# A graph network layer: half-width products of two source blocks, a minimum from turned blanks, and masks on ScalarE

### What is the reference?

```python
h = jnp.maximum(_layernorm(x), 0.0)
for i in range(4):
    msg = jnp.concatenate([h[src], h[dst]], axis=1) @ WM + bM
    s = segment_sum(msg, dst);  mean = s / denom
    mean_sq = segment_sum(msg * msg, dst) / denom
    var = relu(mean_sq - mean * mean);  std = sqrt(var + 1e-30)
    mx = segment_max(msg, dst);  mn = segment_min(msg, dst)
    agg = concatenate([mean, mx, mn, std, var, s], axis=1)
    h_neigh = concatenate([agg, agg * amp, agg * att], axis=1)
    hu = (concatenate([h, h_neigh], axis=1) @ WU + bU) / sqrt(n)
    hm = leaky_relu(batchnorm(hu) @ Wmix + bmix, 0.01)
    h = relu(batchnorm(hm + h)) + h
return x + h
```

### Which lines change?

The maximum and the minimum both come from the values themselves now: the negatives are gone from the table, and a product has 64 output partitions instead of 128. Two neighbouring blocks go to the lower and the upper half of the partitions of one bank, in alternating matmuls; four blocks (a quad) fill a pair of banks, of which there are three. VectorE takes the maximum of a quad in one step of 2 x 482 columns. Then one more matmul for each block adds twice the blank (2^127) where a block has no edge, which turns -2^126 into +2^126, and a second VectorE step takes the minimum. At a chunk's end the two banks of each accumulator are folded, ScalarE copies the halves across the partitions, and VectorE merges them. The sums are cut into two half-width matmuls each. The multiplication of the gathered rows by their masks goes to ScalarE, column by column, into a ring of its own, and the adding follows six steps after the maximum. The blocks go in another order in memory, and the staging of the dense results for the node stage is cut in other places.

```diff
+SUM_LAG = 6
+GM_RING = 3
...
-            nc.vector.memset(blank_row[:, 0:2 * D], -HUGE)
+            nc.vector.memset(blank_row[:, 0:D], -BLANK)
+            nc.vector.tensor_scalar(flip_w[:, :], onesf[:, 0:D], ident[:, NP:NP + 1], 2.0 * BLANK, ALU.mult, ALU.mult).then_inc(S["dve_c"], 1)
...
-                    def products(k):
-                        for q in range(3):
-                            ins = nc.tensor.matmul(G[k % RING][:, 0:CH], split[0:NP + 1, ORDER[k], q, 0:2 * D], columns_of(k, NP + 1),
-                                                   start=q == 0, stop=q == 2)
+                        for k0 in steps_of(i)[::2]:
+                            for q in range(3):
+                                for k in (k0, k0 + 1):
+                                    ins = nc.tensor.matmul(pair_bank(i, k)[half(k), 0:CH], split[0:NP + 1, k, q, 0:D], columns_of(k, NP + 1),
+                                                           start=q == 0, stop=q == 2)
                         ins.then_inc(S["g_ready"], 1)
-                            ins = nc.tensor.matmul(SB[:, 0:CH], split[0:NP, ORDER[k], q, D:3 * D], columns_of(k, NP),
-                                                   start=k == 0 and q == 0, stop=k == TILES - 1 and q == 2)
+                    def flips(i):
+                        wait_at(pe, "g_top", n + i + 2)
+                        for k in steps_of(i):
+                            ins = nc.tensor.matmul(pair_bank(i, k)[half(k), 0:CH], flip_w[0:NP + 1, :], columns_of(k, NP + 1),
+                                                   start=False, stop=True, skip_group_check=True)
+                        ins.then_inc(S["g_flip"], 1)
+                    def sums(i):
+                        if i == 0:
                             wait_at(pe, "s_evac", l * NCH + c + 1)
+                        for k in steps_of(i):
+                            for q in range(3):
+                                for h in range(2):
+                                    ins = nc.tensor.matmul(SB[h * D:(h + 1) * D, 0:CH], split[0:NP, k, q, h * D:(h + 1) * D], columns_of(k, NP),
+                                                           start=k == 0 and q == 0, stop=k == TILES - 1 and q == 2)
+                    for i in range(QUADS):
+                        products(i)
+                        if i > 0:
+                            flips(i - 1)
+                            sums(i - 1)
+                    flips(QUADS - 1)
+                    sums(QUADS - 1)
...
-                        nc.vector.tensor_tensor(accM[k % 2], accM[k % 2], G[k % RING][:, 0:CH], ALU.max).then_inc(S["g_used"], 1)
+                def greatest(n, i):
+                    got, top, _ = quad(i)
+                    wait_at(dve, "g_ready", n + i + 1)
+                        nc.vector.tensor_tensor(top, top, got, ALU.max).then_inc(S["g_top"], 1)
+                def least_of(n, i):
+                    got, _, low = quad(i)
+                    wait_at(dve, "g_flip", n + i + 1)
+                        nc.vector.tensor_tensor(low, low, got, ALU.min).then_inc(S["g_used"], 1)
                 def close_chunk(c):
-                    nc.vector.tensor_tensor(stM, accM[0], accM[1], ALU.max).then_inc(S["m_staged"], 1)
+                    nc.vector.tensor_tensor(FX, TOPS[:, 0, :], TOPS[:, 1, :], ALU.max)
+                    nc.vector.tensor_tensor(FN, LOWS[:, 0, :], LOWS[:, 1, :], ALU.min).then_inc(S["folded"], 1)
+                def merge_halves(c):
+                    wait(dve, "crossed", l * NCH + c + 1)
+                    nc.vector.tensor_tensor(stM[0:D, :], FX[0:D, :], stM[0:D, :], ALU.max)
+                    nc.vector.tensor_tensor(stM[D:2 * D, :], FN[D:2 * D, :], stM[D:2 * D, :], ALU.min).then_inc(S["m_staged"], 1)
...
+                def cross_halves(c):
+                    wait(act, "folded", l * NCH + c + 1)
+                    nc.scalar.copy(stM[0:D, :], FX[D:2 * D, :])
+                    nc.scalar.copy(stM[D:2 * D, :], FN[0:D, :]).then_inc(S["crossed"], 1)
+                def mask_group(g):
+                    wait(act, "joined", n + 1 + RING_G - GM_RING)
+                    for k in range(w):
+                        m = FIRST[r] + t + k
+                        ins = nc.scalar.activation(masked_rows[:, g % GM_RING * GC + k, :], ring[:, b * GC + k, :], ACT.Copy,
+                                                   scale=masks[:, m:m + 1])
+                    ins.then_inc(S["masked"], 1)
...
-                        nc.vector.scalar_tensor_tensor(got, bcast(CNT[:, t:t + w].unsqueeze(2), [P, w, 2 * D]), float(r), got,
-                                                       ALU.is_gt, ALU.mult).then_inc(S["masked"], 1)
-                        nc.vector.tensor_tensor(acc[:, :, 0:2 * D], acc[:, :, 0:2 * D], got, ALU.add).then_inc(S["joined"], 1)
+                        nc.vector.tensor_tensor(acc[:, :, 0:2 * D], acc[:, :, 0:2 * D], masked_rows[:, g % GM_RING * GC:g % GM_RING * GC + w, :],
+                                                ALU.add).then_inc(S["joined"], 1)
...
-                    wait(pool, "g_ready", l * (NCH * TILES) + first + fetched * (last - first) // STATIC - AHEAD)
+                    wait(pool, "g_ready", l * NQ + quad_of(group_at(g) - AHEAD))
```

More of the change, by code:

```diff
@@ L53 @@
 QP = CH * NCH
-BLOCK_W = 9 * D // 2
+BLOCK_W = 3 * D
 RING = 5
+QUAD, QUADS = 4, -(-TILES // 4)
+NQ = NCH * QUADS
+QRING = 3
+BLANK = 2.0 ** 126
 STREAM, GROUPS = 5, TILES // RING
@@ L177, in build @@
         accL = sb("accL", [P, TT * ACCW])
-        split = sb("split", [P, TILES, 3, 3 * D], BF16)
+        flat_split = sb("split", [P, TILES * 9 * D // 2])
+        masks = sb("masks", [P, STATIC])
+        flip_w = sb("flip_w", [P, D], BF16)
         RE = sb("RE", [P, (STREAM + 2) * GB // 2])
@@ L207, in build @@
         aggb = sb("aggb", [P, 1536])
-        bank = [ctx.enter_context(nc.psum_tensor(f"bank{i}", [P, 512], F32)) for i in range(8)]
-        G, SB = [bank[2 + i] for i in range(RING)], bank[7]
+        quad_banks = [ctx.enter_context(nc.psum_tensor(f"bank{2 * i}", [P, 1024], F32)) for i in range(QRING)]
+        bank = [q[:, h * 512:(h + 1) * 512] for q in quad_banks for h in range(2)]
+        bank += [ctx.enter_context(nc.psum_tensor(f"bank{i}", [P, 512], F32))[:, :] for i in range(2 * QRING, 8)]
+        G, PAIR, SB = [bank[2 + i] for i in range(RING)], bank[6], bank[7]
+        QB = [q[:, :].rearrange("p (b n) -> p b n", b=2)[:, :, 0:CH] for q in quad_banks]
         TPS, UPS, BPS = [bank[0], bank[1]], [bank[4], bank[5]], bank[6]
@@ L223, in build @@
         VB = [back[:, b * GB:(b + 1) * GB] for b in range(STREAM, STREAM + 2)]
-        accM = [scr[:, 0:CH], scr[:, CH:2 * CH]]
-        stM = scr[:, 2 * CH:3 * CH]
-        stS = scr[:, 3 * CH:4 * CH]
+        TOPS, LOWS = (scr[:, 2 * k * CH:2 * (k + 1) * CH].rearrange("p (b n) -> p b n", b=2) for k in range(2))
+        stM = scr[:, 4 * CH:5 * CH]
+        stS = scr[:, 5 * CH:6 * CH]
+        FX, FN = aggb[:, 0:CH], aggb[:, CH:2 * CH]
         HUT = scr[:, 0:FC]
@@ L377, in chained, with group_at @@
             return step
+        NG = len(COL_GROUPS)
+        def group_at(g):
+            done = sum(w for _, _, w in COL_GROUPS[0:g + 1])
+            return COL_SPAN[0] + done * (COL_SPAN[1] - COL_SPAN[0]) // STATIC
         block = ctx.enter_context(nc.Block())
@@ L492, in _ @@
                 wait(sp, "st_s", (l * NCH + NCH) * 16 + 16)
-                r = slice(M_GROUPS[-1][0] * 2 * NP, M_GROUPS[-1][1] * 2 * NP)
-                for k, v in enumerate((MT, ST)):
-                    sp.dma_start(v[:, r], dense_d[k, :, r]).then_inc(m_ld[-1], 16)
+                j0, j1 = M_GROUPS[-1][0:2]
+                for k in range(2):
+                    sp.dma_start(dense_at(k, j0, j1), dense_d[k, :, j0 * 2 * NP:j1 * 2 * NP]).then_inc(m_ld[-1], 16)
                 wait(sp, m_ld[-1], l * 32 + 32)
@@ L638, in load_dense @@
                 def load_dense(g):
-                    j0, j1, after = M_GROUPS[g]
+                    j0, j1, after, _ = M_GROUPS[g]
                     chunks = NCH - 1 if j1 * 2 * NP <= (NCH - 1) * CH else NCH
@@ L646, in load_dense @@
                     wait(act, "st_s", (l * NCH + chunks) * 16 + 16)
-                    r = slice(j0 * 2 * NP, j1 * 2 * NP)
-                    for k, v in enumerate((MT, ST)):
-                        nc.scalar.dma_start(v[:, r], dense_d[k, :, r]).then_inc(m_ld[g], 16)
+                    for k in range(2):
+                        nc.scalar.dma_start(dense_at(k, j0, j1), dense_d[k, :, j0 * 2 * NP:j1 * 2 * NP]).then_inc(m_ld[g], 16)
                 with act.If(l < 1):
@@ L654, in _ @@
                         store_table(m)
[L655 to L661, removed]
+                for c in range(NCH):
+                    if c > 0:
+                        evacuate(c - 1)
+                        cross_halves(c - 1)
+                    if c == 1:
+                        store_chunk(0)
+                        clear_sums()
```

(126 more changed lines are left out.)

105 lines of the change are left out of this document (59 added, 46 removed).

### Where does the old version spend its time?

One profiled execution on the slowest core, in us unless ns is written; L12 is line 12 of the kernel. 1 busy time (PEld: TensorE's weight loads), 2 busy tenths in 40 slices (PEclk: granted clock), 3 DMA queues, 4 the chain that ended last, 5 costly groups with the idle time before them and its releaser, 6 DMA issues.

```text
span 4338.8 us, 69789 instructions
## 1 busy us (share of the span) xinstructions
PE 3800.6 (88%) x19240; PEld 1999.6 (46%) x19240; DVE 3513.7 (81%) x7809; ACT 508.9 (12%) x1496; POOL 2235.1 (52%) x2241
## 2 busy tenths in 40 slices
PE   0065999998888999999887999999987999999986
PEld 0032444444456444444466444444466444444465
DVE  6797899988767888888667888888677788888666
ACT  4201000000026000000035000000035000000034
POOL 6204677777500377777500377777500377777500
PEclk9997999999999999999999999999999999999998
DMA  6005999988850555555540555555640555555540
GB/s 194 12 1 149 259 254 252 259 240 229 245 187 17 154 153 160 162 161 166 170 139 21 152 153 159 161 161 166 174 135 21 152 154 157 163 162 164 174 136 31
DMA packets 302958, 667.80 MB, mean 154 GB/s; under 512 B 82191, under 2 KB 180677, under 8 KB 302435
## 3 DMA queue, kind: packets, MB, share of 16 engines
q1 hardware_dynamic: 188676, 419.32, 32.5%
q0 software_dynamic: 81280, 191.65, 16.6%
q10 hardware_dynamic: 32732, 54.15, 3.7%
HBM read 517.17 MB, written 151.72 MB: 154 GB/s over the span
## 4 chain that ended last, share of the span: by engine, by line
PE 71%; DVE 9%; issue 6%; DMA 6%; POOL 4%; ACT 2%; SPq 0%; DVEq 0%; ACTq 0%; POOLq 0%
PE bank L1660 32%; PE bank L1667 32%; PE bank L1744 3%; DMA rows<-table,lists 3%; DMA RE<-vd 2%; POOL rows L818 2%; POOL accL L769 1%; PE bank L1732 1%; DVE RE L1102 1%; DVE accL L1058 1%; DVE accL L1059 1%; DMA accL<-in_dst,scr 1%; POOL left L807 1%; PE bank L1642 1%; ACT scr L693 1%
## 5 line engine op out<-in xcount | busy, mean ns | idle before, releaser
L818 POOL DMA_INDIRECT rows<-table,lists x1828 | 1823.5, 998 | 797.6 <-issue 554.1
L1660 PE MATMUL bank<-RE,split 126*128 126x482 bf16 x7800 | 2024.0, 368 | 109.1 <-DVE scr L1292 89.6
L1667 PE MATMUL bank<-RE,split 125*128 125x482 bf16 x7800 | 2018.9, 368 | 0.0
L1292 DVE TENSOR_TENSOR scr<-scr,bank 128x482 f32<-128x482 f32 x2496 | 1614.7, 654 | 320.6 <-PE bank L1660 248.5
L1660 PEld LDWEIGHTS bank<-RE,split 126*128 126x128 bf16 x7800 | 752.9, 97 | 971.7 <-DVE scr L1292 116.5
L1667 PEld LDWEIGHTS bank<-RE,split 125*128 125x128 bf16 x7800 | 758.8, 97 | 846.7 <-issue 18.7
L568 ACT COPY scr<-bank 128x482 f32<-128x482 f32 x52 | 29.2, 562 | 3233.8 <-PE bank L1667 3233.8
L796 POOL MEMSET accL<- 128x3328 f32 x4 | 11.5, 2872 | 684.9 <-DVE split L1281 683.5
L1346 DVE TENSOR_TENSOR accL<-accL,rows 128x192 f32<-128x192 f32 (+2 forms) x664 | 224.0, 337 | 150.9 <-DMA rows<-table,lists 150.5
L1355 DVE TENSOR_TENSOR accL<-accL,rows 128x384 f32<-128x384 f32 (+2 forms) x664 | 344.4, 519 | 0.0
L1350 DVE SCALAR_TENSOR_TENSOR rows<-CNT,rows 128x384 f32<-128x384 f32 (+2 forms) x664 | 344.4, 519 | 0.0
(11 more groups left out here) (272 smaller groups left out, 2374.3 us busy)
## 6 DMA issues: line engine op xcount, KB each, us to landing
RE<-ohd SPq DMA_DIRECT2D x395, 593.1 KB
RE<-vd SPq DMA_DIRECT2D x130, 593.1 KB
ohd<-RE SPq DMA_DIRECT2D x130, 593.1 KB
rows<-table,lists POOLq DMA_INDIRECT x1828
dense_d<-scr ACTq DMA_DIRECT2D x104, 241.0 KB
accL<-left POOLq DMA_DIRECT2D x40, 625.0 KB, 24.0
split<-dense_d ACTq DMA_DIRECT2D x16, 750.0 KB, 9.5
table<-accL SPq DMA_DIRECT2D x36, 250.0 KB
```

The lines of the kernel that those rows point to most:

```text
L818: nc.gpsimd.indirect_dma_start(ring[:, b * GC + k, :], None, table, bass.IndirectOffsetOnAxis(ap=lists[:, c:c + 1], axis=0)).then_inc(col_ ...
L1292: nc.vector.tensor_tensor(accM[k % 2], accM[k % 2], G[k % RING][:, 0:CH], ALU.max).then_inc(S["g_used"], 1)
L1660: ins = nc.tensor.matmul(G[k % RING][:, 0:CH], split[0:NP + 1, ORDER[k], q, 0:2 * D], columns_of(k, NP + 1), start=q == 0, stop=q == 2)
L1667: ins = nc.tensor.matmul(SB[:, 0:CH], split[0:NP, ORDER[k], q, D:3 * D], columns_of(k, NP), start=k == 0 and q == 0, stop=k == TILES - 1 a ...
```

### How fast was the old version?

| what | value |
|---|---|
| time, median of 3 | 4326.31 us (4323.19 to 4331.25) |
| profiled execution: time, span | 4340.5 us, 4338.8 us |
| PE busy (matmuls) | 3800.6 us, 88% |
| PE weight loads | 1999.6 us, 46% |
| DVE busy | 3513.7 us, 81% |
| ACT busy | 508.9 us, 12% |
| POOL busy | 2235.1 us, 52% |
| mean granted TensorE clock | 0.971 |

### What was predicted before the run?

TensorE was taken to set the dense stage's pace, GpSimd's gathers close behind and limiting the gain. Three layers at 50 us plus 15 for layer 0 gave 165 us, less some jitter: 4175 us, range 4070 to 4300.

### Faster or slower?

The kernel now needs 1.2% more time.

The changed kernel takes 4381.38 us (median of 6 runs, 4368.56 to 4383.82) against 4327.62 us before: ratio 1.0115, 95% interval 1.0096 to 1.0134. It is slower by 54 us, where 4175 us were forecast, 152 us faster.

A forecast was written before the change was run, and what follows sets the result against it.

The forecast's parts named there:

- layers 1 to 3 were to gain 50 us each: Dense stage per layer: 30 us from gathers, 10 before the first, 14 behind the last, less 3 for closing chunks.
- Half-width matmuls run side by side, a chunk's 250 slots take 51 us: TensorE, dense stage: paired half-width products cut a chunk from 300 slots, 61 us, to 250 slots, 51 us.
- VectorE's double step takes 1.15 us: VectorE maximum and minimum: 964 columns take 1.15 us, 28 us a chunk against 31; all its work about 50 us.
- ScalarE has room for the masks: Dense stage: ScalarE can take over the mask multiply, which relieves VectorE of 344 us in all.
- The gathers take about 640 us a layer and the stage gains the 30 us between that and 670: GpSimd, each layer: 457 gathers and some 45 scatters at 1.25 to 1.3 us take about 640 us, not 670.
- The stage gains 10 us before the first gather: Start of each layer's dense stage: 10 us saved before GpSimd's first gather.
- The end of the stage gains 14 us: Dense stage behind the last gather: 66 steps at 1.02 instead of 1.22 us save 14 us.
- Layer 0 gains 15 us: Layer 0's dense stage, with slower gathers and a full VectorE, gains perhaps 15 us.
- The strongest way to the other side was serial half-width matmuls: TensorE: fully serial halves make a chunk 500 slots, 102 us, the kernel about 6400 us; chance of slower 0.16.

### Why was the prediction wrong?

**The main cause.** The change put the masks of the gathered rows into ScalarE's program behind 25 weight loads and the clearing of the sums. Once per layer VectorE waited some 18 us for the first mask, and behind it TensorE (13.9 us in layer 1) and GpSimd (22.3 us). With those loads and the clearing moved into the first chunk, where ScalarE is idle, and nothing else changed, the kernel fell from 1.0115 to 0.9989 of the time before: 54 us, all of the measured loss. VectorE's waits for masks went from 76.4 to 2.8 us.

**Why no gain was left over.** That pause explains the loss, not the whole miss. The forecast was 206 us too low; about 150 of them are missing without the pause too, since with the loads moved the kernel is only 0.1% faster than before the change, which is not clear of noise. The faster engines wait for GpSimd: it issued 77 instructions in 100 us after the change and 76 before it. With only a third of the gathers, the change (with the early loads) took 3902.4 us and the old kernel 4242.43 us: 340 us were there to win, and with all gathers nearly none of them is seen.

**Step by step.** Times of stages are from the profiled executions; layers 1 to 3 were to gain 50 us each and gain 14, 27 and 29 once the pause is gone (7, 4 and 8 with it).

- *Half-width matmuls run side by side, a chunk's 250 slots take 51 us.* Right: 980 matmuls in 100 us with few gathers, chunks of 51.2 us. The Trainium skill says in "TensorE: Matmul & The Clock Gate", section "Part 3: Packing small matmuls — row/col tiling", that matmuls on different tiles of the array run at the same time; this trace agrees, with two tiles of 64 columns that both use the same 126 rows, one matmul per 102 ns against one per 203 ns of full width.
- *VectorE's double step takes 1.15 us.* Right, 1.11 us. Its work in a chunk was put too high, at 50 us: busy for 88.54 of 100 us at 51.2 us a chunk, it has about 45 in layer 1.
- *ScalarE has room for the masks.* The step that failed and made the loss. It has room on average (27% busy), but its instructions go in program order, and the forecast summed busy time without asking what stands ahead of the first mask. Cost: 54 us of the kernel's time.
- *The gathers take about 640 us a layer and the stage gains the 30 us between that and 670.* The mechanism was right, the size was not. With the pause removed the gathers of layers 1 to 3 span 657 to 661 us, against 671 to 676 before: a gain of about 15. The sum of the instructions itself holds: 457 gathers at the measured mean of 0.98 to 0.99 us and 43 scatters at 1.01 to 1.05 us, with 0.3 us behind each, make 641 to 648. What it left out is the time beyond those 0.3 us that GpSimd stands idle, most of it in waits for adds and products: 14 to 20 us a layer.
- *The stage gains 10 us before the first gather.* It gained 6 to 11 in the changed kernel, and 2 to 9 with the loads moved.
- *The end of the stage gains 14 us.* It gained 1 to 4.5 (in layer 1, 82.3 us behind the start of the last gather instead of 86.8). About 70 steps were left after the change and 67 to 70 before it, near the 66 of the forecast; but TensorE waited 5.7 us for one-hot blocks, and behind the longest of these waits it ran slower: 12 matmuls in 2.62 us instead of 1.39 us, with a mean granted clock of 0.76 from 2256 to 2270 us.
- *Layer 0 gains 15 us.* It lost 60. About 19 of them are the pause (that layer came down from 937.0 to 918.0 us). The other 41 have at least one cause that the forecast gave no term: the later add. The old kernel added a group two steps behind its maximum, the new one adds it six behind, and GpSimd's slot stays taken until then. With the pause removed, moving the add from six steps to eight made layer 0 longer by 73 us and the kernel slower by 3.2%; moving it to five made layer 0 shorter by 16 us and the kernel 0.5% faster than the one before the change. GpSimd's waits for adds in layer 0 went with it: 22.5 us before the change, and 44.3, 66.5 and 100.8 us with five, six and eight steps (up to 1160 us of the execution; over all gathers of the layer the last is 114.5 us and the others stay the same within 0.3 us). That the 41 us are wholly the lag is not shown: with four steps and the masks on VectorE layer 0 took 937.2 us, in a kernel whose gathers and whose VectorE were slower too. A lag of two with the masks on ScalarE was not tried.
- *Outside the dense stages* the sum had no term. The rest of the kernel got 10 us longer; the cause stays open.
- *The strongest way to the other side was serial half-width matmuls.* It did not happen; the slower result came from a queue that the sum had set aside as having room.

Layers 1 to 3 and layer 0 run the same code and end with opposite signs. What the rows show of the difference: in layer 0 the DMA share is 0.85 against 0.57 in layer 1, a gather takes 1035 ns in its middle against 991, VectorE also makes the one-hot blocks and waits 32 us for their numbers, and GpSimd waits 79 us for adds against 37, the pause included. Rows that come late are not the difference: VectorE waits for them in both layers, 104 us in layer 0 and 145 us in layer 1. The later add is one cause of layer 0's loss, by the runs above; what the others do was not tested.

### What carries over to other kernels?

When work moves to an idle engine, look at what that engine's program has in front of it at the place where the result is first needed: its busy share says nothing about a block of 25 DMA issues that takes 17 us once per layer, and moving that block into an idle stretch was the whole loss here. Before shortening two engines, look for the third: count its instructions in a fixed window; if their spacing is near what they need back to back, the relief of the others turns into waits. And a later consumer in a small ring is paid by the producer: two more steps of lag cost 3.2% here. Release a slot behind its last reader; when the last reader changes, as here from the add to the mask, look whether the release should change with it.

### What did the runs show of the hardware?

- Matmuls of 64 weight columns on 125 or 126 rows, with outputs on alternating halves of the partitions, start every 102 ns at a granted clock of 1.00, and those of 128 columns every 203 ns. That holds for the products, where the two halves have different moving data (12 of them start in 1.22 us), and for the sums, where both have the same. The weight loads stay hidden: TensorE is 99.93% busy with matmuls while 978 weight loads run in the same 100 us.
- Indirect gathers on GpSimd have no fixed length: 942 ns at the least and 998 ns in the mean before, 995 with the masks on ScalarE and early loads, 1065 with the wider VectorE steps and the masks on VectorE. With a third of the gathers it was 970 ns with the masks on ScalarE (the changed kernel) and 1069 with them on VectorE (the old one). The Trainium skill names a cause of this kind in "GPSIMD Engine Reference", section "8. Key points": GpSimd shares its interfaces to SBUF with VectorE and can be held up by VectorE instructions with two SBUF inputs. The mask multiply and the add are such instructions, so the longer gathers fit; but the kernel before had the masks on VectorE too, at 998 ns, so no run here isolates it.
- DMA issues from ScalarE followed each other every 0.65 us (at 1538.97, 1539.62, 1540.28 us in layer 1), though these loads are of one value per partition. The 25 of a layer took from 1533.60 to 1550.95 us, and the mask behind them started at 1551.33 us.
